# Graph attention with a running segment sum: who copies the gathered rows out of the SBUF ring

## The chip, the cores and the metric

The kernel runs on one core of a Trainium2 chip. The time is that of the whole program on the device, in microseconds (us). The engines that matter here are TensorE (PE in the profile), VectorE (DVE), ScalarE (ACT), GpSimd (POOL) and SyncE (SP, the queue that issues most DMAs).

## The reference, cut to what matters

The graph has 12,500 nodes with 256 features, 200,000 edges sorted by destination, 4 heads of rank 16. The first layer, which takes most of the time, is

```python
src, dst = edge_index
ZU = einsum('nd,kdr->knr', Z, U)                 # 12500 rows of 64 values
zs = ZU[:, src, :]                               # a gather by source
zd = ZU[:, dst, :]                               # sorted: rows of one node tile
logits = (zs * zd).sum(-1) / sqrt(R)
exp_l = exp(logits - segment_max(logits, dst)[:, dst])
alpha = exp_l / (segment_sum(exp_l, dst)[:, dst] + 1e-16)
agg = segment_sum(alpha[..., None] * zs, dst)
ssa = einsum('k,knr,kdr->nd', softmax(head_w), agg, U)
```

followed by a gradient step with `Dmat`, a layer norm, and a second, smaller layer with its own gather and layer norm.

## The kernel before, in words

The edges are cut into 1563 tiles of 128 (`ET`), the nodes into 98 tiles (`NT`). A step pairs one edge tile with one node tile that it touches, so a tile on a border is used by two steps; there are 1660 steps, in 52 blocks of 32 (`B`), each block in four groups of 8 (`G`, `NG`). One call of `period(b, h)` on each of PE, ACT and DVE handles block b; h is b's parity and chooses one of two buffers.

The gathered rows take this way:

- **GpSimd** gathers each edge tile (128 rows of 64 floats) from `z_table` in HBM into `ring`, 32 slots in SBUF (line 558). Before it fills slots again it waits until `copied` says that the steps that use the old tiles have their copy (lines 555 and 556); it asks once for each 8 tiles.
- **SyncE** copies the rows of each step from its slot of `ring` to `zs[h]` with one DMA per step (`copy_steps`, lines 410 to 432). For a group of 8 it loads 8 slot numbers (line 415) and two counts of tiles (line 421) into registers, waits for the tiles (line 424), issues 8 DMAs (line 427), and only then waits for the DMAs of the group before and adds one to `copied` (`landed`, lines 405 to 408). In `turn(b, h)` it does groups 0 and 1 of block b, waits for `x_ready` of block b - 1, loads `resets` (line 443), waits for ACT's copy `xmz`, stores it (line 461), loads an x tile (line 450), and then does groups 2 and 3.
- **VectorE** multiplies `zs` with the destination rows that PE has spread out, and sums by head (`head_products`, lines 838 and 841), and waits before each group for that group's DMAs (`gathered`).

Block b's logits then go through a chain in which DVE and PE take turns: PE transposes the logits (line 1291); DVE scans for the running maximum (906), PE lays it as a row (1294 to 1296), DVE combines (912 to 919), PE makes it a column (1299), DVE scans again (925 to 929), PE (1302), DVE (933 to 939), PE (1305), DVE (942 to 948, `x_ready`), ACT takes the exponential (1495), and PE transposes it (1313). Between these links DVE makes the one-hots of block b + 1, 8 at a time (`next_onehot`, line 829), which PE transposes (1247). Behind the chain DVE scans the sums of block b - 1 (867), and weighs the rows of block b (956, 962). PE then runs its dense part: `multiply_x` twice (1285), `expand(b+1)` (1258) and `add_up(b)` (1272) in turn, 64 small matmuls with 128-column weights each. The next period begins with line 1291, which waits for the logits of the fourth group.

So each engine runs its stream in order, and the semaphores decide. The last block has 28 steps.

Of the kernel before, what the change touches and what calls it, by code (L numbers as in the profile page):

```python
# [47 lines left out]
KR = K * R  # L48
# [29 lines left out]
NY = NT // YT  # L78
# [45 lines left out]
def program(nc, x, xT, src_rows, dst_rows, u, dmat, head_w, weight, attn_l, attn_r, out):  # L124
    ctx = ExitStack()
    with ctx:
# [3 lines left out]
        def sem(name):  # L130
            return ctx.enter_context(nc.semaphore(name))
# [192 lines left out]
        idx_ready = sem("idx_ready")  # L324
        gathered = [[sem(f"gathered{h}{g}") for g in range(NG)] for h in range(2)]
        onehot_ready, oneT_ps, oneT_ready = sem("onehot_ready"), sem("oneT_ps"), sem("oneT_ready")
# [53 lines left out]
        def _(sp):  # L380
# [23 lines left out]

            def landed(h, g, uses):

                sp.wait_ge(gathered[h][g], 16 * G * uses)
                sp.nop(nofuse=True).then_inc(copied, 1)

            def copy_steps(b, h, g, uses):  # L410

                start = type(b) is int and b < 2
                if not start:
                    sp.wait_ge(sums_ps, (B // Q) * (b - 2) + (B // Q // NG) * (g + 1))
                _, slots = nc.values_load_multi_w_load_instructions(
                    irow[0:1, bass.ds(b * B + g * G, G)], engines=[mybir.EngineType.SP], min_val=0, max_val=RING - 1,
                    skip_runtime_bounds_check_because="the vector engine has made them numbers of slots")
                if start and b == 0 and g == 0:
                    sp.wait_ge(tiles_in[0], 16 * G)
                else:  # L420
                    need = [sp.value_load(needs[0:1, bass.ds((b * NG + g) * 2 + i, 1)], min_val=16 * G, max_val=16 * G * EG) for i in range(2)]
                    for i in range(2):
                        sp.wait_ge(tiles_in[i], need[i])
                    sp.nop(nofuse=True)
                here = G if not (type(b) is int and b == NB - 1) else min(G, REAL - b * B - g * G)
                for j in range(here):
                    sp.dma_start(zs[:, h, g * G + j, 0:KR], ring[:, bass.ds(slots[j], 1), :].rearrange("p a c -> p (a c)")  # L427
                                 ).then_inc(gathered[h][g], 16)
                if g >= 1:
                    landed(h, g - 1, uses)  # L430
                elif not (start and b == 0):
                    landed(1 - h, NG - 1, uses - 1 if h == 0 else uses)

            sp.wait_ge(moves_ready, 1)
            sp.wait_ge(dloc_ready, 1)
            for g in range(2):
                copy_steps(0, 0, g, 1)
            sp.wait_ge(reset_ready, 1)
# [12 lines left out]

            def turn(b, h, uses, store, load):

                for g in range(2):
                    copy_steps(b, h, g, uses)
                sp.wait_ge(x_ready, b - 1)
                load_resets(b, h)
                if store:

                    sp.wait_ge(xmz_copied, b - 1)  # L460
                    sp.dma_start(rows_of(xmz_table, (b - 2) * YT, YT), xmz.rearrange("p (t d) -> p t d", t=YT)).then_inc(xmz_out, 16)
                if load:
                    load_tiles(b - 1, 1 - h)
                for g in range(2, NG):
                    copy_steps(b, h, g, uses)

            for g in range(2, NG):
                copy_steps(0, 0, g, 1)
            sp.wait_ge(prep_read, 6)
            load_tiles(0, 0)  # L470
            for g in range(NG):
                copy_steps(1, 1, g, 1)
            with nc.sync.Fori(1, NB // 2 - 2) as i:
                for h in range(2):
                    turn(2 * i + h, h, i + 1, True, True)
            for b in range(NB - 4, NB):
                turn(b, b % 2, b // 2 + 1, b - 2 < NY, b - 1 < NY)

# [125 lines left out]
        def _(dve):  # L604
# [226 lines left out]

            def head_products(b, h, g, uses):

                dve.wait_ge(zd_ready, NG * b + g + 1)

                here = G if not (type(b) is int and b == NB - 1) else min(G, REAL - b * B - g * G)
                dve.wait_ge(gathered[h][g], 16 * (G * (uses - 1) + here))
                V.tensor_tensor(prod[:, :, :], zs[:, h, g * G:(g + 1) * G, 0:KR],  # L838
# [46 lines left out]
            def period(b, h, uses, reused=True, more=True):  # L885
# [6 lines left out]
                def next_onehot(g):  # L892
                    if more:
                        make_onehot(b + 1, 1 - h, g, reused)
                        return

                    if g == 0:
                        begin_scan(b - 1)
                    scan_parts(state_a, SCAN_PARTS[2 * g:2 * g + 2])
                for g in range(NG):  # L900
                    head_products(b, h, g, uses)
                dve.wait_ge(resets_in[h], 16 * uses)
# [747 lines left out]
```

## Time and profile before

| | us |
|---|---|
| median of 3 runs (2580.52 to 2605.1) | 2580.95 |
| the profiled execution: its own time | 2613.47 |
| its span, first to last instruction | 2611.6 |
| PE busy in the span | 2034.3 (78%) |
| POOL busy | 1724.5 (66%) |
| DVE busy | 1688.4 (65%) |
| ACT busy | 1151.8 (44%) |
| mean granted TensorE clock | 0.672 of full speed |

The span is the profiled execution without the few us around it, and no engine's share is near 1. The periods run from about 125 us to about 2200 us; the second layer and the two norms fill the rest. An engine's waits have to be read by the instruction that stands behind them.

### The profile page before, as it was taken

The page shows a single profiled execution, that of the slowest core. Times are in us where ns is not written, and L with a number is a line of the kernel's source. Part 1 is how long each engine was busy: PE and PEld are TensorE (multiplying, and loading weights), DVE is VectorE, ACT ScalarE, POOL GpSimd, SP SyncE. Part 2 cuts the span into 40 slices and gives each one's busy share as a digit, 9 for nine tenths or more (in the row PEclk, how much of TensorE's full clock was granted, in tenths as well). Part 3 has the DMA queues.
Part 4 walks back from the last instruction along what each step waited for, and adds up shares of the span by engine and source line. Part 5 has one row for each costly group of instructions (what it writes and reads, how often), then busy time and mean ns, then how long its engine had stood idle before and what let it go on. Part 6 is the DMA issues. An engine that isn't in the chain of part 4 may idle for free.

```text
span 2611.6 us, 51172 instructions
## 1 busy us (share of the span) xinstructions
PE 2034.3 (78%) x11921; PEld 1769.7 (68%) x11922; DVE 1688.4 (65%) x5415; ACT 1151.8 (44%) x3036; POOL 1724.5 (66%) x1832
## 2 busy tenths in 40 slices
PE   9588786977877787669779786778766877967885
PEld 9388675866866676558668675767655867646774
DVE  6455676666666656765666657565676665855667
ACT  1024444344354445353443443434434343555777
POOL 2777677677777776777777667677576771127774
PEclk9555757657567657675675666665767565989898
DMA  9322223223323322333233223232233325944454
GB/s 292 67 59 62 66 65 67 65 62 71 67 63 68 71 62 62 66 66 70 62 70 68 62 64 69 58 68 64 58 63 70 68 60 177 300 147 132 146 161 129
DMA packets 406587, 232.88 MB, mean 89 GB/s; under 512 B 284096, under 2 KB 371434, under 8 KB 406506
## 3 DMA queue, kind: packets, MB, share of 16 engines
q1 hardware_dynamic: 346666, 154.11, 21.7%
q0 software_dynamic: 59840, 77.87, 13.9%
q8 instruction: 29, 0.48, 0.1%
q14 instruction: 52, 0.43, 0.1%
HBM read 134.80 MB, written 42.55 MB: 68 GB/s over the span
## 4 chain that ended last, share of the span: by engine, by line
PE 31%; POOL 21%; issue 14%; DVE 12%; SPq 10%; DMA 9%; ACT 1%; POOLq 1%; DVEq 0%; ACTq 0%
POOL arena L558 17%; PE bank L1258 9%; PE bank L1272 9%; SPq L427 8%; DMA arena<-z_table,sslot 6%; PE bank L1285 3%; DVE arena L829 3%; DVE xto L829 2%; POOL xin L597 2%; POOL xTb L599 2%; PE bank L1379 2%; PE bank L1157 2%; DMA xTb<-x_table,dst 2%; PE bank L1383 1%; PE bank L1247 1%
## 5 line engine op out<-in xcount | busy, mean ns | idle before, releaser
L558 POOL DMA_INDIRECT arena<-z_table,sslot x1563 | 1493.2, 955 | 622.9 <-issue 450.1
L1472 ACT ACTIVATE arena<-bank 128x272 f32<-128x272 f32 x416 | 274.1, 659 | 743.7 <-PE bank L1272 691.6
L838 DVE TENSOR_TENSOR xin<-arena,bank 128x512 f32<-128x512 f32 x208 | 143.1, 688 | 650.1 <-DMA arena<-arena 294.9
L1258 PE MATMUL bank<-arena 128*128 x3328 | 546.5, 337 | 0.1
L1258 PEld LDWEIGHTS bank<-arena 128*128 128x128 f32 x3328 | 539.2, 252 | 10.4 <-issue 0.6
L1449 ACT ACTIVATE acc<-xTb 128x68 f32 x1600 | 361.4, 311 | 17.3 <-issue 11.7
L1272 PE MATMUL bank<-arena 128*128 128x68 f32 x1664 | 280.8, 343 | 0.0
L867 DVE TENSOR_TENSOR_SCAN xTb<-bank,arena 128x198 f32<-128x198 f32 x612 | 273.3, 524 | 7.6 <-issue 1.2
L1272 PEld LDWEIGHTS bank<-arena 128*128 128x128 f32 x1664 | 272.6, 257 | 1.2 <-DVE arena L962 0.2
L1459 ACT ACTIVATE arena<-bank 128x1024 f32<-128x1024 bf16 x208 | 210.2, 1010 | 33.7 <-PE bank L1247 32.9
L1272 PE MATMUL bank<-arena,xto 128*128 128x68 f32 x1248 | 198.9, 332 | 1.8 <-DVE arena L962 1.7
L1272 PEld LDWEIGHTS bank<-arena,xto 128*128 128x128 f32 x1248 | 194.2, 246 | 2.2 <-issue 1.9
L1247 PE MATMUL bank<-ident_b,arena 128*128 128x128 bf16 x832 | 107.4, 310 | 111.8 <-DVE arena L829 110.1
L1285 PE MATMUL bank<-mz,dspace 128*128 128x256 f32 x392 | 189.8, 636 | 0.0
L597 POOL DMA_INDIRECT xin<-x_table,src x98 | 94.2, 961 | 131.1 <-DMA x_table<-arena 101.6
L829 DVE TENSOR_SCALAR arena<-iota_b,didx 128x128 f32<-128x128 bf16 x832 | 176.6, 297 | 3.2
L1247 PEld LDWEIGHTS bank<-ident_b,arena 128*128 128x128 bf16 x832 | 80.2, 140 | 141.9 <-DVE arena L829 111.2
L1291 PE MATMUL bank<-ident,agn 128*128 128x128 f32 x52 | 23.6, 454 | 192.2 <-DVE agn L841 192.2
L841 DVE TENSOR_REDUCE agn<-xin 128x32 f32<-128x512 f32 x208 | 142.7, 686 | 7.2
L1291 PEld LDWEIGHTS bank<-ident,agn 128*128 128x128 f32 x52 | 12.6, 242 | 196.5 <-DVE agn L841 196.5
L829 DVE TENSOR_SCALAR xto<-iota_b,didx 128x128 f32<-128x128 bf16 x624 | 132.8, 297 | 3.2
L1247 PE MATMUL bank<-ident_b,xto 128*128 128x128 bf16 x624 | 80.6, 310 | 67.2 <-DVE xto L829 65.1
(253 smaller groups left out, 2929.7 us busy)
## 6 DMA issues: line engine op xcount, KB each, us to landing
arena<-arena SPq DMA_DIRECT2D x1660, 32.0 KB
arena<-z_table,sslot POOLq DMA_INDIRECT x1563
dspace<-in_xT SPq DMA_DIRECT2D x49, 256.0 KB
xmz_table<-agn SPq DMA_DIRECT2D x49, 256.0 KB
x_table<-arena SPq DMA_DIRECT2D x14, 896.0 KB, 4.5
arena<-in_x SPq DMA_DIRECT2D x13, 896.0 KB, 11.7
out<-arena SPq DMA_DIRECT2D x12, 896.0 KB, 4.5
xin<-in_xT SPq DMA_DIRECT2D x8, 896.0 KB, 7.6
```

The lines of the kernel that those rows point to most:

```text
L427: sp.dma_start(zs[:, h, g * G + j, 0:KR], ring[:, bass.ds(slots[j], 1), :].rearrange("p a c -> p (a c)")).then_inc(gathered[h][g], 16)
L558: pool.indirect_dma_start(ring[:, e % RING, :], None, z_table, bass.IndirectOffsetOnAxis(ap=sslot[:, e:e + 1], axis=0)).then_inc(tiles_in[ ...
L597: pool.indirect_dma_start(xin[:, h, t, :], None, x1_table, bass.IndirectOffsetOnAxis(ap=src1[:, n:n + 1], axis=0)).then_inc(rows_in[h][t], 16)
L829: last = V.tensor_scalar(hot(h, j), iota_b[:, :], didx[:, h, j:j + 1], None, ALU.is_equal)
L867: part_done = V.tensor_tensor_scan(to[:, c0:c1, :].rearrange("p c j -> p (c j)"), same_row[:, 0:(c1 - c0) * (B + 1)], sums[:, c0:c1, :].re ...
L1247: last = T.transpose(tr_ps[g % 2][:, u * P:(u + 1) * P], top(hot(h, g * G + u)), ident_b[:, :])
L1258: last = T.matmul(zd_ps[g % 2][:, u * KR:(u + 1) * KR], onehotT[:, g * G + u, :], zf[:, bass.ds(tiles[u], 1), :].rearrange("p a c -> p (a ...
L1272: last = T.matmul(sum_ps[q % 2][:, (u % Q) * AW:(u % Q + 1) * AW], hot(h, u), zs[:, h, u, :], start=True, stop=True)
L1285: last = T.matmul(zd_ps[1][:, t * D:(t + 1) * D], xe[:, 1 - h, c, t * P:(t + 1) * P], mz[:, c, :], start=(c == 0), stop=(c == DC - 1))
L1449: A.activation(acc[:, bass.ds(tiles[u % G], 1), :].rearrange("p a c -> p (a c)"), state[:, :, 1 + u], ACT.Copy).then_inc(state_stored, 1)
L1459: A.activation(onehotT[:, g * G:(g + 1) * G, :].rearrange("p j e -> p (j e)"), tr_ps[g % 2][:, :], ACT.Copy).then_inc(oneT_ready, 1)
L1472: A.activation(sums[:, :, 1 + q * Q:1 + (q + 1) * Q].rearrange("p c j -> p j c"), sum_ps[q % 2][:, 0:Q * AW].rearrange("p (j c) -> p j c", ...
```

## The change

SyncE no longer copies. Its `check_rows(b, g)` loads the two counts, waits for the tiles, and adds one to a new semaphore, `rows_here`. VectorE copies the rows of block b + 1 in `copy_rows`, one `tensor_copy` of 128 x 64 floats per step, after the one-hots of the same group, inside period b; the last one of a group adds one to `copied`, for which `head_products` now waits too. The four groups of block 0 are copied before the first period. Ring, gathers, and the instructions of PE, ACT and POOL stay as they are.

```diff
-            def copy_steps(b, h, g, uses):
-                start = type(b) is int and b < 2
-                if not start:
-                    sp.wait_ge(sums_ps, (B // Q) * (b - 2) + (B // Q // NG) * (g + 1))
-                _, slots = nc.values_load_multi_w_load_instructions(
...
-                for j in range(here):
-                    sp.dma_start(zs[:, h, g * G + j, 0:KR], ring[:, bass.ds(slots[j], 1), :].rearrange("p a c -> p (a c)")
-                                 ).then_inc(gathered[h][g], 16)
-                if g >= 1:
-                    landed(h, g - 1, uses)
...
+            def check_rows(b, g):
...
+                    for i in range(2):
                         sp.wait_ge(tiles_in[i], need[i])
...
+                sp.nop(nofuse=True).then_inc(rows_here, 1)
...
-                for g in range(2):
-                    copy_steps(b, h, g, uses)
+                for g in range(NG):
+                    check_rows(b, g)
                 sp.wait_ge(x_ready, b - 1)
                 load_resets(b, h)
...
-                for g in range(2, NG):
-                    copy_steps(b, h, g, uses)
...
+            def copy_rows(b, h, g):
+                _, slots = nc.values_load_multi_w_load_instructions(
+                    irow[0:1, bass.ds(b * B + g * G, G)], engines=[mybir.EngineType.DVE], min_val=0, max_val=RING - 1,
+                    skip_runtime_bounds_check_because="the vector engine has made them numbers of slots")
+                dve.wait_ge(rows_here, NG * b + g + 1)
+                here = G if not (type(b) is int and b == NB - 1) else min(G, REAL - b * B - g * G)
+                for j in range(here):
+                    last = V.tensor_copy(zs[:, h, g * G + j, 0:KR], ring[:, bass.ds(slots[j], 1), :].rearrange("p a c -> p (a c)"))
+                last.then_inc(copied, 1)
...
-                dve.wait_ge(gathered[h][g], 16 * (G * (uses - 1) + here))
+                dve.wait_ge(copied, NG * b + g + 1)
...
                     if more:
                         make_onehot(b + 1, 1 - h, g, reused)
+                        copy_rows(b + 1, 1 - h, g)
                         return
...
             for g in range(NG):
                 make_onehot(0, 0, g, False)
+            dve.wait_ge(moves_ready, 1)
+            dve.wait_ge(dloc_ready, 1)
+            for g in range(NG):
+                copy_rows(0, 0, g)
```

On VectorE, in the loop's period, the first group of one-hots and the next link of the chain, before (line 829 makes one-hots; 912 reads the row that PE has laid):

```order
L829 TENSOR_SCALAR arena<-iota_b,didx 128x128 [waits sums_ps]
L829 TENSOR_SCALAR arena<-iota_b,didx 128x128 x7
L912 COPY x1T<-bank 1x384 [waits ends_row]
L913 COPY carry<-carry 1x4
L914 REGISTER_ALU
```

And now (line 808 makes one-hots, 813 loads the slot numbers, 819 copies; six more pairs of ISA and COPY follow the last row, and then line 902, which was line 912):

```order
L808 TENSOR_SCALAR xto<-iota_b,didx 128x128 [waits sums_ps]
L808 TENSOR_SCALAR xto<-iota_b,didx 128x128 x7
L813 ISA
L813 TENSOR_LOAD tspace
L816 ISA
L819 ISA [waits rows_here]
L819 COPY arena<-arena 128x64
L819 ISA
L819 COPY arena<-arena 128x64
L819 ISA
```

Nothing stood between one-hots and link before; now a register load, a wait and 8 copies do, and the same at all four groups.

On SyncE, in `turn`, the last copy of group 1 and what follows it, before:

```order
L427 DMA arena<-arena 128x64
L407 ISA
L456 REGISTER_ALU [waits gathered00]
L443 ISA [waits x_ready]
L443 DMA xTb<-reset_rows 128x1x128
L461 ISA [waits xmz_copied]
L461 DMA xmz_table<-agn 128x2x256
L450 ISA
L450 DMA dspace<-in_xT 128x2x256
L414 REGISTER_ALU
L415 ISA [waits sums_ps]
L415 TENSOR_LOAD tspace
```

And now, from the loads of the counts for group 3:

```order
L407 TENSOR_LOAD x1T
L407 ISA x3
L407 TENSOR_LOAD x1T
L407 ISA x2
L437 REGISTER_ALU [waits tiles_in0,tiles_in1]
L424 ISA [waits x_ready]
L424 DMA xTb<-reset_rows 128x1x128
L442 ISA [waits xmz_copied]
L442 DMA xmz_table<-agn 128x2x256
L431 ISA
L431 DMA dspace<-in_xT 128x2x256
```

The 32 DMAs of a turn are gone, and groups 2 and 3 no longer stand behind the waits for `x_ready` and `xmz_copied`.

## Rows read from the trace of the kernel before

**Rows 1.** Waits, whole run: line <- releaser: us in total, times, longest us.
```profile
DVE xin L838 <- DMA arena<-arena: 294.9, 59, 9.9
PE bank L1291 <- DVE agn L841: 192.2, 31, 10.4
...
POOL arena L558 <- SPq L408: 107.2, 56, 13.0
```

**Rows 2.** One line's instructions, L1291: one for each period.
```profile
L1291 PE MATMUL bank<-ident,agn x52: 421/474/478, 125.0 to 2180.2; 128*128 128x128 f32 x52
```

**Rows 3.** Windows, one a period: length, busy us (instructions) by engine, PEclk, DMA.
```profile
core 0: us, PE busy (x) PEld busy (x) DVE busy (x) ACT busy (x) POOL busy (x), PEclk, DMA share, GB/s
928.10:972.50 44.40, 39.15 (x185) 35.42 (x185) 26.29 (x85) 17.36 (x49) 31.67 (x34) 0.50 0.31 67
972.50:1008.20 35.70, 25.89 (x187) 22.10 (x186) 25.69 (x85) 21.51 (x66) 18.82 (x21) 0.74 0.25 57
```

**Rows 4.** Chain of waits, a slow period: start us, us, what.
```profile
928.26 0.23 PE bank L1291
...
969.32 3.42 PE bank L1272 x16
972.74 0.23 PE bank L1291
```

**Rows 5.** Timeline, TensorE, a fast period: start, us, instructions, idle before.
```profile
1008.19 0.48 PE L1291 MATMUL bank<-ident,agn 128*128 128x128 f32 x1 [5.15 <-DVE agn L841]
...
1037.61 1.95 PE L1272 MATMUL bank<-arena 128*128 128x68 f32 x16
...
1049.34 0.48 PE L1291 MATMUL bank<-ident,agn 128*128 128x128 f32 x1 [9.77 <-DVE agn L841]
```

**Rows 6.** Timeline, GpSimd, in the period from 972.5.
```profile
998.76 0.94 POOL L558 DMA_INDIRECT arena<-z_table,sslot  x1 [10.12 <-SPq L408]
```

**Rows 7.** Chain of waits, same period: SyncE's store, and the last copy of group 2.
```profile
989.21 0.41 SPq L461
...
997.43 0.51 SPq L427
```

**Rows 8.** Timeline, the chain beside the second one-hots of a period.
```profile
932.79 1.70 DVE L829 TENSOR_SCALAR xto<-iota_b,didx 128x128 f32<-128x128 bf16 x8
932.91 0.58 PE L1299 MATMUL bank<-ones,carry 1*128 1x1 f32 x2 [0.79 <-DVE carry L919]
934.42 0.14 DVE L925 COPY ccol<-bank 128x1 f32<-128x1 f32 x1
```

**Rows 9.** Timeline, prices: 14 copies with a register slot, 4 short scans.
```profile
937.04 0.56 DVE L933 TENSOR_TENSOR_SCAN back<-rnext,bank 1x32 f32<-1x32 f32 x4
...
2213.48 3.24 DVE L994 COPY acc<-xTb 128x68 f32 x14 [0.15 <-DVE xTb L867]
```

**Rows 10.** One line's instructions, L1437: ACT's load of 8 registers (min/median/max ns).
```profile
L1437 ACTq TENSOR_LOAD <-tspace x200: 538/549/762, 210.3 to 2186.2; - x100
```

**Rows 11.** Timeline, where the fourth group of one-hots ends: PE and ACT.
```profile
940.77 2.02 PE L1285 MATMUL bank<-mz,dspace 128*128 128x256 f32 x4
940.80 0.31 ACT L1495 ACTIVATE xin<-xin 128x128 f32<-128x128 f32 x1 [1.52 <-DVE xin L948]
```

**Rows 12.** Timeline, a fast period: the weighing of four groups, and PE's first sums.
```profile
1027.00 2.48 DVE L962 TENSOR_TENSOR arena<-arena,bank 128x512 f32<-128x512 f32 x4
1028.52 3.89 PE L1272 MATMUL bank<-arena 128*128 128x68 f32 x32
```

**Rows 13.** One line's instructions, L558: all gathers (min/median/max ns, first and last start).
```profile
L558 POOL DMA_INDIRECT arena<-z_table,sslot x1563: 938/944/2024, 69.7 to 2152.7; - x196
```

**Rows 14.** Timeline: a gather beside the one-hots of a group.
```profile
1012.57 1.00 POOL L558 DMA_INDIRECT arena<-z_table,sslot  x1 [0.30 <-issue]
1012.82 1.70 DVE L829 TENSOR_SCALAR xto<-iota_b,didx 128x128 f32<-128x128 bf16 x8
```

**Rows 15.** Chain of waits: a gather's way from issue to landing.
```profile
1007.50 2.42 DMA arena<-z_table,sslot
```

More of the change, by code:

```diff
@@ L324, in program @@
         idx_ready = sem("idx_ready")
-        gathered = [[sem(f"gathered{h}{g}") for g in range(NG)] for h in range(2)]
+        rows_here = sem("rows_here")
         onehot_ready, oneT_ps, oneT_ready = sem("onehot_ready"), sem("oneT_ps"), sem("oneT_ready")
@@ L403, in _ @@
                 sp.dma_start(rows_of(z_table, g * T7, T7), zf[:, g * T7:(g + 1) * T7, :]).then_inc(z_out[g // T7], 16)
-            def landed(h, g, uses):
-                sp.wait_ge(gathered[h][g], 16 * G * uses)
-                sp.nop(nofuse=True).then_inc(copied, 1)
-            def copy_steps(b, h, g, uses):
-                start = type(b) is int and b < 2
-                if not start:
-                    sp.wait_ge(sums_ps, (B // Q) * (b - 2) + (B // Q // NG) * (g + 1))
-                _, slots = nc.values_load_multi_w_load_instructions(
[L416 to L421, printed above, removed]
+            def check_rows(b, g):
+                need = [sp.value_load(needs[0:1, bass.ds((b * NG + g) * 2 + i, 1)], min_val=16 * G, max_val=16 * G * EG) for i in range(2)] if not (type(b) is int and b == 0 and g == 0) else []
+                if need:
                     for i in range(2):
                         sp.wait_ge(tiles_in[i], need[i])
-                    sp.nop(nofuse=True)
-                here = G if not (type(b) is int and b == NB - 1) else min(G, REAL - b * B - g * G)
-                for j in range(here):
-                    sp.dma_start(zs[:, h, g * G + j, 0:KR], ring[:, bass.ds(slots[j], 1), :].rearrange("p a c -> p (a c)")
-                                 ).then_inc(gathered[h][g], 16)
-                if g >= 1:
-                    landed(h, g - 1, uses)
-                elif not (start and b == 0):
-                    landed(1 - h, NG - 1, uses - 1 if h == 0 else uses)
+                else:
+                    sp.wait_ge(tiles_in[0], 16 * G)
+                sp.nop(nofuse=True).then_inc(rows_here, 1)
             sp.wait_ge(moves_ready, 1)
@@ L830, in make_onehot, with head_products @@
                 last.then_inc(onehot_ready, 1)
-            def head_products(b, h, g, uses):
+            def copy_rows(b, h, g):
[7 more added lines that the diff above has]
+                last.then_inc(copied, 1)
+            def head_products(b, h, g):
                 dve.wait_ge(zd_ready, NG * b + g + 1)
-                here = G if not (type(b) is int and b == NB - 1) else min(G, REAL - b * B - g * G)
-                dve.wait_ge(gathered[h][g], 16 * (G * (uses - 1) + here))
+                dve.wait_ge(copied, NG * b + g + 1)
                 V.tensor_tensor(prod[:, :, :], zs[:, h, g * G:(g + 1) * G, 0:KR],
```

14 lines of the change are left out of this document (7 added, 7 removed).

## The prediction

> **What bounds the kernel now.** I read the waits of the whole run first. PE's line 1291, once a period, found the logits missing 31 times, 192.2 us in all, so 6.2 us each; DVE waited 59 times for SyncE's copies, 294.9 us; GpSimd waited 56 times for SyncE, 107.2 us [rows 1]. The reader is to see that part of the periods end in a wait and the others don't. The 52 starts of line 1291 lie from 125.0 to 2180.2 [rows 2]: 51 intervals, 2055.2 us, 40.3 each.
>
> Then one period of each kind. In the **slow** one PE's sums run right up to the next line 1291, 972.74 - 928.26 = 44.5 us, at a granted clock of 0.50 of full speed, the level of 1.2 GHz, through all of it. In the **fast** one the clock is 0.74 on average, so the upper level of 2.4 GHz holds for about half; PE's sums end at 1037.61 + 1.95 - 1008.19 = 31.4 us after the start, and then PE is idle for 9.8 us until DVE's products are there [rows 3, 4, 5]. Both kinds issue the same work (185 and 187 matmul records), so the work alone doesn't decide which it is. Check: 31 x (31.4 + 6.2) + 20 x 44.5 = 1166 + 890 = 2056, against 2055.2.
>
> What the fast periods wait for: in the one from 972.5 SyncE stores `xmz` at 989.21, issues its last copy of group 2 at 997.43, and only then frees the slots; GpSimd has stood still for 10.1 us when it starts again at 998.76 [rows 6, 7]. So SyncE's one stream holds up both the rows and the gathers. GpSimd by itself is near: a gather takes 0.94 us and 0.30 between two, 1.25; 1563 of them are 1954 us [rows 13, 14], 38.3 an interval.
>
> **The change, part by part.** *SyncE.* 32 DMAs a period go, and so does freeing behind `xmz`. That takes away the 192 us of PE's waits, as far as nothing else is late. The count loads that stay (two a group) lie ahead of the rows' use and cost nothing: the cover is a whole period. If DVE came to a group before them, each would cost about a microsecond, in the chain.
>
> *VectorE.* 32 copies a period come in, behind the one-hots. Is anything free there? Beside the second one-hots PE's answer (line 1299) is there at 932.91 + 0.58 = 933.5, but DVE makes one-hots until 934.4 and goes straight to the next link [rows 8]. DVE is late at that link already, so a copy there delays the chain by its whole length; the first and third groups look the same. The fourth is different: after its one-hots PE runs `multiply_x(0)` from 940.77 to 942.8, while ACT's exponential is done by 941.1 [rows 11]: 1.7 us of cover, so the fourth copies are hidden. Behind them the weighing moves: its first quarter ends at 1027.00 + 0.62 = 1027.6 and PE's first sums start at 1028.52, 0.9 us later [rows 12]; 1.3 us of copies overrun that by 0.4 in a fast period. At the slow clock PE comes later and the cover holds.
>
> *Price of a copy.* No row shows this one unhindered. Nearest is DVE's own copy with a slot from a register, 14 in 3.24 us, 0.23 each, of 68 floats, but each waits for the one two before it: the upper bound. The lower is four scans of 32 elements in 0.56, 0.14 each, or their pace, 0.12 without the last one's end [rows 9]. A gain is excluded, since DVE has this work for the first time. I take 0.16, nearer the low end, as these copies wait for nothing but the group's first: 8 x 0.16 = 1.3 us a group. The register load, 0.55 us on ACT [rows 10], should be handled while DVE still makes one-hots: nothing (if exposed, 0.55 a group). Exposed: 3 x 1.3 = 3.9 us a period.
>
> The Trainium skill (VectorE: DVE Perf Modes, The TRN2 errata) gives 58 cycles plus half the elements for an fp32 copy within SBUF, by which I estimate 0.09 us each and 2.3 us a period in place of 3.9, so +75 and not +157 in the sum below; no row here shows so fast a pace for two such instructions.
>
> *The gathers.* DVE now wants the rows of b + 1 within period b. SyncE's wait counts whole tiles of 8, and the ring has 32 slots: a group of 8 gathers takes 8 x 1.25 = 10 us and lands 2.4 us later [rows 13, 15], 12.4 us, and from the first copies of a period to its fourth, three groups further, it is about 9 + 3.9 = 13 us (the fourth one-hots end some 12 us after line 1291 [rows 4, 11], the first some 3). That is close; where borders of tiles fall badly a group is late and stops DVE in the chain. Bounds: 0 and the 2.4 of a landing; I take 1.2 a period.
>
> *The sum.* Fast: 31.4 + 3.9 + 0.4 + 1.2 = 36.9 (before 37.6). Slow: 44.5 + 3.9 + 1.2 = 49.6 (before 44.5). Once, in the first period, DVE is early: block 1 needs the first 64 gathers, which from 69.7 on at 1.25 each are issued by 149.7 and landed by 152 [rows 13, 15], and DVE would be there at about 140: 12 us. With n fast intervals, 51 x 49.6 - 12.7 n + 12 = 2542 - 12.7 n. If n stays 31 it is 2148, +93. But n is chosen anew: the clock rises in one period and not in the next with the same work, so it hangs on where the dense part falls, and all lengths change. Half is my guess for a new rhythm: n = 26, 2212, **+157 us**. Against the profiled execution that is 2613 + 157 = 2770; the three runs had a median 32 us below it (other counts of fast periods would do that: they differ by 44.5 - 37.6 = 6.9 each, so about five), so 2581 + 157 = 2738, and I say 2740. The tail behind the loop is untouched.
>
> **The rivals.**
> *Faster.* The freed waits win: copies at 0.12, no gather late, so fast 31.4 + 2.9 = 34.3 and slow 47.4, and most periods are fast. Then it is 51 x 47.4 - 13.1 n + 12 = 2429 - 13.1 n; from n = 31 on it gains over 1%, and n = 35 gives 1971, -84, about 2497. For it: PE would no longer stand idle at the end of a fast period. Against: GpSimd's 1954 us leave little more. With my prices n would have to be 41. Chance 0.13.
> *No change.* Low prices with n near 29, or mine with n from 37 to 40: about 2581. Chance 0.12.
> *Dear copies.* Each at 0.23 with its register load in the open: 2.4 us a group. Fast 31.4 + 7.2 + 1.5 + 1.2 = 41.3, slow 44.5 + 7.2 + 0.7 + 1.2 = 53.6; n = 26 gives 2734 - 320 + 12 = 2426, +371, about 2950. Chance 0.07.
> *The port.* A gather that starts beside the one-hots took 1.00 instead of 0.94 [rows 13, 14]: something holds GpSimd back a little. If each group of copies stopped it for its whole 1.3 us, an interval of gathers would be 38.3 + 5.2 = 43.5, just over my mean of 43.4; late rows would then stretch the fast periods by 2 us: 2790. The Trainium skill (SBUF — State Buffer, SBUF: two separate sides) has this as a trap: an fp32 copy within SBUF locks a port that GpSimd needs for its DMA descriptors. By that rule the stop is whole, by the row 0.06. Chance 0.08.
> *My forecast*, n from 18 to 35 at middle prices: 0.60.
>
> **How the numbers follow.** About 1% is what a measurement of this kernel can tell. Slower: 0.60 + 0.07 + 0.08 = 0.75; within 1%: 0.12; faster: 0.13. Range: n = 18 with my prices is +258, 2840, and a little of the dear case above it; downwards no more than some 0.15 may stay out, which is the faster rival but for its near part: 2565. So 2565 to 2860. Within the slower case alone it is 2630 to 2860.
>
> **What would show it.** The wait of DVE for rows at line 838 is gone and PE's wait before line 1291 nearly so; a period at clock 0.50 throughout lasts about 49.6 us, one with a rise about 36.9; line 819 shows 32 copies at a pace of 0.16; GpSimd waits longer for free slots in slow periods, now on DVE; the DMA share falls. I am wrong if copies fit beside PE's answers, if far more than 31 intervals are fast, or if DVE waits at the copies for more than 2 us a period.

## The result

The changed kernel takes 2928.4 us, median of 10 runs (2881.84 to 2951.22), against 2595.16 us for the kernel before (10 runs, 2578.81 to 2623.39): ratio 1.121, interval 1.114 to 1.129. It is slower, as forecast, but by about twice as much: some +330 us, not +157, and outside the range. The ratio is one of the faster runs only (up to 2924.81 us for the changed kernel), since five of its ten runs came out over 1.5% above the fastest; by the two medians it would be 1.128. The profiled execution took 2921.16 us.

The head of the page of the changed kernel, TensorE and its granted clock in 40 slices, and its groups for the gathers, the copies and the one-hots:

```profile
span 2919.2 us, 50865 instructions
...
PE 2303.6 (79%) x11921; PEld 2032.2 (70%) x11922; DVE 1886.4 (65%) x7076; ACT 1154.4 (40%) x3036; POOL 1736.0 (59%) x1832
...
PEclk9555556656555655555565555555655555698897
...
q1 hardware_dynamic: 107626, 99.61, 10.8%
...
L537 POOL DMA_INDIRECT arena<-z_table,sslot x1563 | 1504.8, 963 | 899.8 <-issue 456.8
...
L819 DVE COPY arena<-arena 128x64 f32 x1660 | 218.1, 215 | 101.5 <-SPq L413 101.0
L808 DVE TENSOR_SCALAR arena<-iota_b,didx 128x128 f32<-128x128 bf16 x832 | 172.8, 289 | 3.2
```

TensorE does the same 11921 instructions but is busy 2303.6 us: it ran them at a lower clock, 5 or 6 tenths in nearly every slice of the loop. That is the first thing to see. The second is that the copies themselves are cheap: 1660 in 218.1 us, 0.13 each.

Waits of the whole run (line <- releaser: us in total, times, longest):

```profile
POOL arena L537 <- DVE arena L819: 382.8, 96, 17.0
...
DVE arena L819 <- SPq L413: 101.0, 36, 6.6
...
PE bank L1307 <- ACT xin L1489: 85.1, 34, 7.9
...
PE bank L1285 <- DVE agn L830: 1.6, 1, 1.6
```

TensorE's 192.2 us of waiting ahead of the logits' transpose [rows 1] are 1.6 us now (its line is 1285 in the changed kernel): that gain of the change is real. In its place VectorE waits 101.0 us for rows in front of its copies, GpSimd waits 382.8 us for VectorE to free slots where it waited 107.2 for SyncE [rows 1], and TensorE waits 85.1 us for the exponential. The line of the transpose itself, and three intervals from one such transpose to the next:

```profile
L1285 PE MATMUL bank<-ident,agn x52: 275/421/475, 119.0 to 2489.0; 128*128 128x128 f32 x52
```

```profile
core 0: us, PE busy (x) PEld busy (x) DVE busy (x) ACT busy (x) POOL busy (x), PEclk, DMA share, GB/s
503.20:537.10 33.90, 26.60 (x186) 22.64 (x186) 29.36 (x117) 17.34 (x49) 23.33 (x25) 0.72 0.18 40
722.20:773.40 51.20, 39.50 (x185) 35.39 (x185) 29.85 (x117) 17.41 (x49) 31.35 (x32) 0.50 0.15 33
867.10:914.00 46.90, 39.34 (x186) 35.51 (x186) 29.82 (x117) 17.47 (x49) 22.93 (x24) 0.50 0.14 31
```

From 119.0 to 2489.0 the 51 intervals take 2370.0 us; before it was 2055.2 [rows 2], so 315 of the difference lie here. The middle row is an interval with a wait for rows, the last one without. The third kind, the first row, has the upper level of the clock to its last sum; of the 49 intervals between the first and the last, five have that, and three of those stand idle somewhere on the way (34.0 to 37.4 us). Only two are like this row, with no idle gap.

Where the wait for rows comes from, in the timeline of that middle interval (start us, us, instruction, idle before it and releaser):

```profile
724.83 0.91 DVE L819 COPY arena<-arena 128x64 f32 x8
726.48 0.94 POOL L537 DMA_INDIRECT arena<-z_table,sslot  x1 [12.99 <-DVE arena L819]
729.14 0.93 DVE L819 COPY arena<-arena 128x64 f32 x8
732.58 1.06 DVE L819 COPY arena<-arena 128x64 f32 x8
738.30 0.94 POOL L537 DMA_INDIRECT arena<-z_table,sslot  x1 [0.30 <-issue]
739.55 0.94 POOL L537 DMA_INDIRECT arena<-z_table,sslot  x1 [0.30 <-issue]
740.90 1.16 DVE L819 COPY arena<-arena 128x64 f32 x8 [4.85 <-SPq L413]
```

```profile
743.43 0.48 PE L1307 MATMUL bank<-ident,xin 128*128 128x128 f32 x1 [4.48 <-ACT xin L1489]
```

GpSimd stands 13 us with a full ring. The first copies of the interval free slots, it starts at 726.48 and gathers without a pause; but the fourth copies want rows of that very stretch, and come 4.85 us late. Behind them in VectorE's order is the input of the exponential, so TensorE stands idle for 4.48 us between the two halves of `multiply_x`.

### The profile page after: what moved, and what is told of

Read it like the earlier page. It is cut to its first block, busy times and chain, and to the rows that moved or that the text cites. A ratio compares the mean times of both kernels' runs of the same rounds, so it can differ in the third digit from the quotient of the medians.

```text
span 2919.2 us, 50865 instructions
## 1 busy us (share of the span) xinstructions
PE 2303.6 (79%) x11921; PEld 2032.2 (70%) x11922; DVE 1886.4 (65%) x7076; ACT 1154.4 (40%) x3036; POOL 1736.0 (59%) x1832
## 4 chain that ended last, share of the span: by engine, by line
PE 53%; DVE 18%; POOL 12%; issue 9%; DMA 5%; DVEq 2%; ACT 1%; POOLq 0%; SPq 0%; ACTq 0%
PE bank L1266 21%; PE bank L1252 20%; POOL arena L537 8%; DVE arena L819 4%; DMA arena<-z_table,sslot 4%; PE bank L1279 3%; DVE arena L808 2%; DVE xto L808 2%; POOL xin L576 2%; DVE xTb L856 2%; POOL xTb L578 2%; PE bank L1373 2%; PE bank L1151 2%; DVEq L813 1%; PE bank L1377 1%
## 5 line engine op out<-in xcount | busy, mean ns | idle before, releaser
L537 POOL DMA_INDIRECT arena<-z_table,sslot x1563 | 1504.8, 963 | 899.8 <-issue 456.8
L1252 PEld LDWEIGHTS bank<-arena 128*128 128x128 f32 x3328 | 669.9, 306 | 18.0 <-issue 9.6
L1252 PE MATMUL bank<-arena 128*128 x3328 | 674.9, 392 | 8.5 <-DVE xin L827 8.4
L1266 PE MATMUL bank<-arena 128*128 128x68 f32 x1664 | 338.8, 393 | 1.5 <-DVE arena L952 1.4
L1266 PEld LDWEIGHTS bank<-arena 128*128 128x128 f32 x1664 | 330.8, 305 | 2.3 <-DVE arena L952 1.9
L819 DVE COPY arena<-arena 128x64 f32 x1660 | 218.1, 215 | 101.5 <-SPq L413 101.0
L1266 PE MATMUL bank<-arena,xto 128*128 128x68 f32 x1248 | 262.2, 404 | 6.8 <-DVE arena L952 6.8
L1266 PEld LDWEIGHTS bank<-arena,xto 128*128 128x128 f32 x1248 | 256.8, 316 | 7.5 <-issue 7.4
L952 DVE TENSOR_TENSOR arena<-arena,bank 128x512 f32<-128x512 f32 x208 | 129.0, 682 | 1.8
```

The lines of the kernel that those rows point to most:

```text
L537: pool.indirect_dma_start(ring[:, e % RING, :], None, z_table, bass.IndirectOffsetOnAxis(ap=sslot[:, e:e + 1], axis=0)).then_inc(tiles_in[ ...
L819: last = V.tensor_copy(zs[:, h, g * G + j, 0:KR], ring[:, bass.ds(slots[j], 1), :].rearrange("p a c -> p (a c)"))
L1252: last = T.matmul(zd_ps[g % 2][:, u * KR:(u + 1) * KR], onehotT[:, g * G + u, :], zf[:, bass.ds(tiles[u], 1), :].rearrange("p a c -> p (a ...
L1266: last = T.matmul(sum_ps[q % 2][:, (u % Q) * AW:(u % Q + 1) * AW], hot(h, u), zs[:, h, u, :], start=True, stop=True)
```

## What an interval looks like in each kernel

The falls of the clock turned out to be the main thing, so here is one table for all kernels, worked out from the traces. Counted are the 49 intervals between the first and the last. "No rise": the granted clock stays at the lower level (1.2 GHz) all through TensorE's dense part, which begins at `multiply_x(0)`. "Whole rise": it goes to the upper level (2.4 GHz), and TensorE is nowhere idle for over 0.4 us from the dense part's start to the last sum. "Rise with a gap": it goes up, and there is such an idle gap. Each with its number and mean length.

```
kernel            mean   no rise    whole rise   rise with a gap
before            40.3   19, 44.2   30, 37.8      0
changed           46.2   30, 48.8    2, 33.9     17, 43.2
e1_dummy          41.7    6, 46.7   23, 39.3     20, 42.8
e2_ring48         41.2    9, 47.5   10, 34.3     30, 41.5
e3_late           42.0   21, 44.2    5, 39.0     23, 40.7
e4_fourth         45.2   13, 46.8    1, 35.2     35, 44.9
e5_delay          47.8   44, 48.0    0            5, 45.6
e6_late48         42.5   31, 44.3    3, 37.4     15, 39.9
e7_before48       39.5   19, 44.1   30, 36.6      0
e8_spfirst        38.6   15, 44.1   34, 36.2      0
e9_short_delay    45.4   21, 47.1    0           28, 44.1
e10_long_delay    46.6   35, 48.1    0           14, 43.0
e11_delay_end     41.3    7, 46.8    1, 34.8     41, 40.5
e12_spfirst48     38.3   15, 44.1   34, 35.8      0
e13_fill_gap      45.4   30, 49.7   10, 35.0      9, 42.6
e14_fill_end      47.9   26, 49.7    2, 36.6     21, 46.7
e15_fill_expand   40.5    6, 49.9   23, 35.9     20, 43.0
```

## The experiments

Each job ran its kernels beside the kernel before on one chip; ratios are to that. Two theories stood at the start. ROWS: what costs is the wait for rows at the fourth copies. CHAIN: any copies behind the one-hots lengthen the chain and lose the clock, with rows or without.

**The copies without anything else.** The kernel before, with 8 wait-free copies of the same form behind each group of one-hots; the DMA copies stay.

```
+                        for j in range(G):
+                            V.tensor_copy(scratch[:, (g % 2) * G + j, :], zf[:, g * G + j, :])
```

> The kernel before, with 8 more copies of 128 x 64 floats on VectorE behind each group of one-hots of the next block, from a table to a scratch place; SyncE still copies the rows. They have the length of the changed kernel's copies (0.10 us apart, 0.8 us a group) but wait for nothing. Theory ROWS (what costs is that the fourth copies wait for gathered rows, in the chain and between the two dense stretches at whose place the clock used to rise): slow intervals grow by 2.4 us, fast ones, which wait for SyncE anyway, by less than 1; about +50 to +80 us over before, clock near 0.66. Rival CHAIN (any longer chain loses the rises of the clock, rows or not): +200 us or more, clock near 0.60.

Measured: 2691.43 us, ratio 1.031 (1.024 to 1.039). The work of the copies at their place costs 82 us, a quarter of what was lost: just above what ROWS expected and far below CHAIN. It isn't only length, though: 20 of the 43 rises now have a gap, all of them ahead of the sums.

**A larger ring.** The changed kernel with 48 slots, so that no rows are late.

```
-RING = 4 * G
+RING = 6 * G
...
```

(The slot numbers and GpSimd's count of free groups are adapted to it.)

> The changed kernel with 48 slots in the ring for 32, so GpSimd may be two groups further ahead; VectorE's copies stay where they are. Theory ROWS: the wait of VectorE before its fourth copies (101 us in all with 32 slots) goes nearly to zero, the clock rises again in about half of the intervals, and the time is 2580 to 2680 us. Rival CHAIN: the wait goes, but the clock stays near 0.60 and the time falls by the waits alone, to about 2800 to 2850.

Measured: 2678.18 us, 1.030 (1.022 to 1.038); 250 us of the loss are gone. Its wait for rows, 20.8 us of it before 160 us:

```profile
DVE arena L823 <- SPq L413: 27.6, 6, 7.3
```

ROWS holds: 250 us hang on a wait which in sum took 101.0 - 27.6 = 73 us. Where do the other 177 come from?

**The copies elsewhere.** Each group's copies at the head of its own `head_products`, a period later, with 32 slots and SyncE looking for groups 2 and 3 behind the stores as in the kernel before:

```
             def head_products(b, h, g):
+                copy_rows(b, h, g)
                 dve.wait_ge(zd_ready, NG * b + g + 1)
...
                         make_onehot(b + 1, 1 - h, g, reused)
-                        copy_rows(b + 1, 1 - h, g)
```

> The changed kernel with the copies of a group moved from behind the next block's one-hots to just before that group's products, a period later, where VectorE waits for TensorE's expansion in slow intervals; SyncE checks groups 2 and 3 after the stores again. Ring 32 as before. Both theories expect the slow interval back at 44 us, since the chain is as short as before. ROWS: rows are wanted some 20 us later, so no wait for them but what GpSimd's 38 us an interval gives; 2480 to 2580 us, clock 0.66 or more. CHAIN: 2560 to 2600 us. If the copies cost in the open wherever they stand, more than 2650.

Measured: 2697.22 us (2642.26 to 2726.94, 4 runs; beside 2609.08 for before, no interval), above what either theory said, and by its median in the third range (copies that cost in the open wherever they stand); the spread of the runs leaves that open. The interval without a rise is back at 44.2, so the chain is as short as before; but 23 of 28 rises now have a gap.

The changed kernel with only its fourth group moved, behind the input of the exponential:

```
-                        copy_rows(b + 1, 1 - h, g)
+                        if g < NG - 1:
+                            copy_rows(b + 1, 1 - h, g)
...
                 V.tensor_tensor(xexp, mid_ps[:, 0:P], rev, ALU.subtract).then_inc(x_ready, 1)
+                if more:
+                    copy_rows(b + 1, 1 - h, NG - 1)
```

> The changed kernel with only the fourth group of copies moved, behind the operation that ends the chain (x_ready), so that its wait for rows no longer stands before ScalarE's exponential and TensorE's second dense stretch; it now delays the scan and the weighing. ROWS: the pair of dense stretches is closed again and the clock rises in more intervals (0.62 to 0.66); but sums that wait for the weighing still lose: 2700 to 2850 us. CHAIN: 2880 to 2930 us, as changed.

Measured: 2854.25 us, 1.094 (1.088 to 1.100), just above the range of ROWS. The clock rises in 36 of 49 intervals instead of 19, and still little is won: in 35 of them TensorE then waits for the weighing, which now has the late copies ahead of it, and the clock is given back. The wait for rows only found another victim.

**A delay with no cause but itself.** If the wait for rows is harmful by its place and length alone, a delay without any rows must do the same. The kernel with 48 slots and 16 more copies ahead of the fourth row copies.

```
+                        if g == NG - 1:
+                            for j in range(2 * G):
+                                V.tensor_copy(scratch[:, j, :], zf[:, j, :])
                         copy_rows(b + 1, 1 - h, g)
```

> Changed kernel with a ring of 48 slots, so no wait for rows, plus 16 copies of the same form (zf to an unused piece of SBUF) between the fourth one-hots and the fourth row copies: a wait-free delay of about 1.8 us (2 x 0.91 us of the group of 8 in the run with dummy copies) at the place where the changed kernel waited 101 us / 51 = 2.0 us a period for rows. DELAY (whatever comes late there loses itself and the clock's rise, the reason of its lateness does not matter): 2850 to 2930 us, mean interval 44.5 to 46, granted clock about 0.61. SUM (a late copy costs only its own length): 2678 + 51 x 1.8 = 2770 us, 2745 to 2795. HARMLESS (the loss of the changed kernel came through GpSimd and the late gathers, not through the copies' place on the chain): under 2720 us.

Measured: 2981.4 us, 1.151 (1.139 to 1.162), above even DELAY's range. Nothing rests on this run, since the piece of SBUF wasn't unused: the copies land on the one-hots of the first eight steps of every other period, so that kernel sums other numbers. The later `e10_long_delay` repeats it with free buffers.

**Three more kernels beside it.** Late copies with 48 slots:

> Changed kernel with the ring of 48 slots and each group's copies moved from behind the one-hots of the period before to the place just ahead of its own product. The chain beside the one-hots is then as short as before the change, no rows are late, VectorE does 32 copies more a period (3.3 to 3.9 us) at the start of a period, where TensorE was seen to wait for it. PLACE (the copies hurt by their place on the chain and by the row wait, not by VectorE's 3.9 us of work): 2500 to 2620 us, with slow intervals of 44.2. WORK (the start of the period is on the path as well, products then hold TensorE): 2640 to 2720 us, as with 32 slots (2697).

Measured: 2715.78 us, 1.046 (1.034 to 1.058). The number is WORK's; the reason that WORK gave is seen only in part, in 15 raised intervals where TensorE waits for products ahead of the third expansions. It isn't faster than with 32 slots: 31 intervals have no rise although each is as short as before, 44.3.

The kernel before with the ring of 48 and nothing else:

> Kernel before with the ring of 48 slots and nothing else. Control for the runs with 48 slots: if the larger ring by itself brings something (fewer waits of GpSimd for the ring, which before already had some), the part of the -250 us seen with 48 slots that is the ring's own shows here. ROWS: within 20 us of before, since the kernel before has no row wait on the chain. RING: 30 us or more below before.

Measured: 2570.87 us, 0.993 (0.989 to 0.997). The ring alone is worth some 20 us of the 250, the most that ROWS allowed.

The kernel before with SyncE's new order and nothing else: the copies of groups 2 and 3 ahead of the wait for `x_ready` and of the stores.

```
-                for g in range(2):
+                for g in range(NG):
                     copy_steps(b, h, g, uses)
                 sp.wait_ge(x_ready, b - 1)
...
-                for g in range(2, NG):
-                    copy_steps(b, h, g, uses)
```

> Kernel before, DMA copies kept, but SyncE issues the third and fourth group's row copies of a turn ahead of the wait for x_ready and the stores, as the changed kernel orders its checks. The slots of the ring come free earlier or later only by SyncE's own order. ORDER (part of the change's loss is this order of SyncE, which puts the resets' load and the stores behind rows that come late): over 2620 us. ROWS (the order is harmless as long as VectorE does not wait for rows): 2560 to 2620 us, within 1% of before.

Measured: 2528.06 us, 0.977 (0.969 to 0.986), **faster than the kernel before** by 1.4 to 3.1%, and under what either theory expected. What GpSimd waited for SyncE, 107.2 us in 56 waits [rows 1], is here

```profile
POOL arena L556 <- SPq L408: 7.6, 25, 0.3
```

So this part of the change is a gain by itself, and the loss is all the larger: the copies on VectorE turn 2528 into 2928.

**How long a delay.** The 48 slots again, with 8 or 16 copies into buffers that are free then.

```
+            spots = [prod[:, q, :] for q in range(G)] + [t[:, a:a + KR] for t in (rev, xexp, eexp) for a in (0, KR)] + [spot, fwd0[:, 0:KR]]
+            def delay():
+                for q in range(8):
+                    V.tensor_copy(spots[q], zf[:, q, :])
...
+                        if g == NG - 1:
+                            delay()
                         copy_rows(b + 1, 1 - h, g)
```

> Changed kernel with 48 slots (no wait for rows, 2678 us) plus 8 wait-free copies between the fourth one-hots and the fourth row copies, about 0.9 us a period. Half the dose of the next run. STEP (the loss is one of the clock, once the delay closes the way to its rise): part of the rises lost, 2780 to 2900 us, that is more than 2 us lost for each us of delay. SUM (a late copy costs its own length): 2678 + 51 x 0.9 = 2724 us, 2705 to 2745.

> The same with 16 copies, about 1.8 us a period, now into buffers that are free at that time (in the run before with 16 copies they overwrote a part of the first one-hots). STEP: 2930 to 3010 us as that run (2981), every interval of its steady part 47.5 to 48.5 and the granted clock never at its upper level in it; what is overwritten has no part in the time. SUM: 2770 us, 2745 to 2800.

Measured: 2678 us without (an earlier job; the kernel before took 2609 us there and 2611 here), **2881.34** with 0.9 us of delay a period (1.107, 1.096 to 1.118), **2959.97** with 1.8 (1.139, 1.128 to 1.150). The first 0.9 us costs 203 / 51 = 4.0 us a period, the second 1.5. That is a step, as said, where SUM had 2724 and 2770. (The longer one came out a little under the run before it, and in 14 intervals the clock did rise, where I expected none.) Behind 160 us no rows were late in either, so a wait for rows needs nothing but its length to do what it did.

The place decides. The same 16 copies at the period's end, behind the fourth weighing:

```
                 for g in range(NG):
                     weigh(g)
+                if more:
+                    delay()
```

> The same 16 copies (1.8 us a period), but behind the fourth weighing at a period's end, so after everything for which TensorE waits in that period and ahead of the next period's products. PLACE (the price is one of the place on the chain): 2670 to 2740 us, no more than 1.2 us a period. WORK (any 1.8 us more on VectorE costs as much, wherever it stands): above 2850 us, as the run with the same copies before the fourth row copies.

Measured: 2686.24 us, 1.033 (1.022 to 1.044): 8 us for the same work, within the spread of either kernel (2675.2 to 2692.52, against 2675.88 to 2705.65 without the copies). PLACE holds, and VectorE's amount of work is no bound here.

What the short delay does, in its own trace. First an interval with a rise, in three windows, and one without:

```profile
456.70:471.50 14.80, 7.51 (x46) 4.91 (x46) 14.06 (x84) 10.69 (x37) 9.94 (x11) 0.50 0.11 23
471.50:480.90 9.40, 7.75 (x48) 6.37 (x46) 9.10 (x31) 1.90 (x4) 7.27 (x8) 0.86 0.31 84
480.90:501.00 20.10, 20.10 (x97) 20.10 (x96) 7.21 (x13) 4.82 (x8) 15.12 (x17) 0.50 0.15 31
544.30:591.40 47.10, 39.57 (x186) 35.47 (x186) 30.30 (x125) 17.41 (x49) 31.00 (x32) 0.50 0.15 36
```

and TensorE's timeline where the second window goes over into the third:

```profile
475.43 3.87 PE L1265 MATMUL bank<-arena 128*128 x32
480.64 1.77 PE L1279 MATMUL bank<-arena,xto 128*128 128x68 f32 x8 [1.34 <-DVE arena L965]
```

At the upper clock TensorE is through with its expansions at 479.3 and stands idle for 1.34 us until the first rows are weighed. At 480.9 the clock is given back, and the sums and expansions that are left run for 20.1 us at 1.2 GHz without a pause. In all 28 intervals with a rise of this kernel there is a gap, and in none are sums at the upper clock to the end. In the kernel before there is no gap in any of 30, nor in the three variants of it that leave VectorE's chain alone.

**Before with both gains.** SyncE's order and 48 slots:

> Kernel before with its DMA copies, SyncE's order of the changed kernel (third and fourth group's copies ahead of the wait for x_ready and the stores; 2528 us by itself) and the ring of 48 slots (2571 us by itself). ADD (both gains come from rows that land earlier and add up in part): 2480 to 2525 us. SAME (one of them already takes all of the wait for rows): 2520 to 2560 us.

Measured: 2524.69 us, 0.974 (0.963 to 0.986). The number lies where the ranges of ADD and SAME meet; beside the 2528.06 of SyncE's order alone it says SAME: one of them takes it nearly all. This or `e8_spfirst` is the version that beats both kernels.

**Is the gap the cause?** That the clock falls behind a gap could still be mere company: both might come from the longer chain. So the gap is filled, with six useless matmuls ahead of the first sums in the kernel with the short delay, and as a control the same six behind the last sums, where TensorE had no gap.

```
+                def fill(n):
+                    if more:
+                        pe.wait_ge(oneT_ready, NG * (b + 1) + 3)
+                        for _ in range(n):
+                            T.matmul(psum[2][:, 0:KR], ident[:, :], ones[:, 0:KR], start=True, stop=True)
...
+                fill(6)
                 add_up(b, h, 0, 4)
```

> The kernel with 48 slots and the delay of 8 copies (2881 us), and on TensorE 6 useless fp32 matmuls of 64 columns ahead of the first sums, where it stood idle for 1.1 to 1.4 us in intervals with a rise. They take about 6 x 0.24 = 1.45 us at the upper clock and 2.9 at the lower (3.87 us for 16 expansions of the same form). GAP (the idle time makes the clock fall): the rises last longer and those intervals go from 44.3 to 36 to 41 us, while intervals without a rise go from 47.1 to 50; in sum 2740 to 2850 us, faster with more work. ANYWAY (the fall does not hang on the gap): every interval 1.5 to 2.9 us longer, 2960 to 3030 us.

> The same kernel with the same 6 matmuls, but behind the last sums of a period, where TensorE had no gap. Both theories of the run before it expect here what plain work costs: 51 x 2.5 = 130 us more than 2881, 2980 to 3050 us, with the falls behind the gap before the sums as they were (length at the upper clock 6.8 us of an interval with a rise). If this run gains as well, it is the amount of work on TensorE and not the gap that matters.

Measured: 2907.21 us in the gap (1.122, 1.114 to 1.130), 3033.3 at the end, both beside 2593.49. **The same matmuls cost some 100 us less in the gap than at the end**, in one job: 126 by the medians, 79 between the nearest single runs (2918.37 and 2997.63). The timeline of TensorE and two windows of the filled kernel:

```profile
724.19 3.87 PE L1265 MATMUL bank<-arena 128*128 x32
727.90 1.50 PE L1301 MATMUL bank<-ones,ident 128*128 128x64 f32 x12
729.24 3.90 PE L1279 MATMUL bank<-arena 128*128 128x68 f32 x32
```

The first window is an interval whose rise holds, the second one without a rise:

```profile
705.40:740.10 34.70, 27.16 (x197) 23.12 (x197) 30.20 (x125) 17.31 (x49) 22.12 (x23) 0.75 0.15 38
656.00:705.00 49.00, 41.39 (x195) 37.51 (x194) 30.36 (x125) 17.32 (x49) 30.47 (x32) 0.50 0.15 34
```

No interval with a rise has a gap ahead of the sums any more, and ten keep the upper clock to the end at 35.0 us, 9 us less than the mean of 44.1 without filling and in spite of more work. The other nine hold it for 13.7 us instead of 6.8, and lose it behind the next gap, of 1.8 to 2.3 us ahead of the third expansions. With the control 20 still lose it behind the same gap, of 1.1 to 1.5 us. So the gap is the cause of the fall: shown. (What makes so many intervals not rise at all isn't; see the end of the next section.) The traces of all 17 kernels agree: in none of these intervals does the clock fall within the dense part without such a gap just before it. My number for the sum, 2740 to 2850, was missed all the same: only 19 of 49 intervals had a rise, after 28, and the other 30 take 49.7.

The other gap, ahead of the third expansions, in the kernel with 48 slots:

```
+                fill(8)
                 if more:
                     expand(b + 1, 2)
```

> The changed kernel with 48 slots (2678 us) and 8 useless matmuls of the same form ahead of the third group of expansions, where TensorE stood idle for 1.8 to 2.1 us in 18 of 49 intervals, the clock falling behind it. They take 1.9 us at the upper clock, 3.9 at the lower. GAP: those 18 intervals go from 41.7 to 36 to 39 us, the 9 without a rise and the 12 whose clock falls earlier become 3.9 longer: about even, 2630 to 2730 us. ANYWAY: 51 x 3 = 150 us more, 2790 to 2860 us.

Measured: 2697.8 us (2654.73 to 2720.2), 1.042 (1.034 to 1.050). Of this gap 0.43 us are left in one interval, 23 rises are whole instead of 10, the other 20 have a gap ahead of the sums, and what the filling costs takes it back (49.9 us an interval without a rise, after 47.5): even with the 2678.18 without it, as GAP expected.

## Why the prediction was off

**The three places on the chain: right, oversized.** An interval with neither rise nor a wait for rows went from 44.4 [rows 3] to 46.9, so 2.5 us for three groups and not 3.9. The step that was too dear is the price of a copy: I took 0.16. The first group at 539.63 is followed by VectorE's next instruction at 540.57:

```profile
539.63 1.02 DVE L819 COPY arena<-arena 128x64 f32 x8
540.57 0.53 DVE L902 COPY x1T<-bank 1x384 f32<-1x384 f32 x1
```

8 copies in 0.94 us, 0.12 each, at my lower bound's pace of 0.12 [rows 9]. The Trainium skill's price (VectorE: DVE Perf Modes, The TRN2 errata), by which I had estimated 0.09 a copy and 2.3 us a period, was nearer to the 2.5 than mine.

**The register loads: right.** They take 0.6 us each but VectorE's idle time ahead of the copies is 101.5 us of which 101.0 is the wait for rows.

```profile
L813 DVEq TENSOR_LOAD <-tspace x208: 591/598/835, 97.5 to 2457.0; - x104
```

**The port: hardly any of the rival's stop.** A gather takes 944 ns in the usual case before [rows 13] and after, and all of them together 1504.8 us after 1493.2: 12 us in the whole run, where the rival had 5.2 a period. But some single gathers are stopped. In the changed kernel, and in `e14_fill_end`, where 16 copies stand in a row:

```profile
515.93 2.02 POOL L537 DMA_INDIRECT arena<-z_table,sslot  x1 [0.30 <-issue]
517.11 0.89 DVE L819 COPY arena<-arena 128x64 f32 x8
```

```profile
540.85 2.99 POOL L538 DMA_INDIRECT arena<-z_table,sslot  x1 [0.30 <-issue]
542.18 0.89 DVE L883 COPY xin<-arena 128x64 f32<-128x64 f32 x8
542.99 0.89 DVE L824 COPY arena<-arena 128x64 f32 x8
```

Each ends with the copies beside it, 1.08 and 2.05 us late. Of the 207 gathers that touch a copy in the changed kernel, 16 take over 1.1 us. By the rule of the Trainium skill (SBUF — State Buffer, SBUF: two separate sides) a stop would have been whole; for these few the trace agrees, for most gathers beside a copy it shows no stop.

**The gathers: mechanism right, mean size near.** Rows late at the fourth copies, by tiles of 8 and a ring of 32, as described. Of the 101.0 us 20 lie before 150 us, mostly the first period, for which I had 12; the other 81 are 1.6 a period, where I took 1.2.

**The slow interval: right, in part by luck.** 49.6 was forecast, and the 30 without a rise are 48.8: a chain too long by 1.4 and a wait for rows too short by some 0.9 nearly cancel.

**The fast interval and its number: the step that failed.** "Fast: 31.4 + 3.9 + 0.4 + 1.2 = 36.9" and "half is my guess for a new rhythm: n = 26". A delay was added to a fast interval as if the clock stayed what it was. I had seen the margins (1.7 us at the exponential, 0.9 at the weighing [rows 11, 12]) and even found that the copies overrun the second by 0.4 us; and I priced that at 0.4. It is a gap of TensorE in the middle of its dense part, and behind it the clock is given back and some 20 us of work take twice as long. Of the 26 there are 2, or 5 with the three that end at the upper clock in spite of a gap. The 17 raised intervals with a gap take 43.2 in the mean, and 14 of them lose the clock: 5 behind the gap at the exponential, 6 behind the one ahead of the sums, 3 behind the one ahead of the third expansions. The other 30 have no rise, and 23 of them have the gap at the exponential; that this wait keeps the clock down is likely, as 36 intervals rise in `e4_fourth` where it is moved away, but the 19 without a rise in the kernel before have no gap at all. With my own 49.6, 36.9 and n = 26 the mean interval is 43.1; measured are 46.2 in the steady part, and 3.1 x 51 = 160 us is the miss.

**The cover of the fourth copies: half right.** At the lower clock the 1.3 us didn't show: 46.9 is three groups' worth. In raised intervals the cover wasn't there: even with no rows late (`e2_ring48`) 12 of 40 had a gap ahead of the sums and 18 ahead of the third expansions.

**"I am wrong if DVE waits at the copies for more than 2 us a period".** It waited 101.0 / 51 = 2.0. The threshold was the right place to look at, and set by the wrong price.

**The sum of the parts**, as the runs have it: SyncE's order alone 2593 to 2528, -65; the copies on the chain in place of the DMAs, with no rows late, 2528 to 2678, +150 (the larger ring is worth 3 of it, 2528 to 2525); the late rows 2678 to 2928, +250, of which 73 are waiting and the rest, by the table, intervals that run longer at the lower clock. These steps come from different jobs, in which the kernel before was at 2593 to 2611, so each is good to some 15 us.

**Open.** Which intervals rise at all. In `e6_late48` and in `e13_fill_gap` intervals of the same length follow on one another with no rise, five and more in a row, with nothing in their rows that sets them off from one that rises. When they start is the one difference that I found, and no run here varied that alone. Nor was it tried to keep rows on time with 32 slots on VectorE.

## What to carry to other kernels

Where the granted clock falls behind a short idle gap, as here, a delay isn't worth its length: 0.9 us on the chain cost 4.0 us a period, and 1.8 us at another place of the same engine no more than 0.2. So look, in the raised stretches, for how much margin the dense engine has before each of its inputs, and price an edit that eats it by what the clock takes back. And take a change apart before judging it: here a reordering of one queue was worth 65 us by itself, hidden under a loss of 400.

## What was new about the hardware

- The granted clock fell to 1.2 GHz behind idle gaps of TensorE of 0.7 to 1.4 us in the middle of dense work (1.34 us at 480.6 above), and filling the gap with useless matmuls kept it up. Over all 17 traces, of 222 gaps of 0.7 us or more that began at the upper clock, 221 were followed by a fall before the last sum of their interval. The Trainium skill (TensorE: Matmul & The Clock Gate, HAM oscillation — how this bites in real kernels) has idle gaps between bursts as the cause of a lost clock, but names longer ones; these runs show that shorter ones do it here.
- It doesn't fall behind every one: in `e15_fill_expand` a gap of 0.64 us ahead of the sums passed in the interval from 614.7, and one of 0.74 in that from 461.1 did not. Of the 47 gaps from 0.4 to 0.7 us in all traces 24 passed, and of the longer ones a single one, of 1.09 us at 2033.1 in `e2_ring48`. So the length of a gap alone doesn't decide.
- A matmul that computes nothing can be nearly free where it keeps an engine busy: six a period brought 2881 to 2907 us in the gap and to 3033 at the end.
- A row of VectorE's copies within SBUF can hold a gather of GpSimd until it is over (2.02 and 2.99 us for 0.94, above), and mostly doesn't: what matters is when the two meet, and here it cost 12 us in a run.
